# A gated cross-attention block with a mixture of experts: other steps for three V products, the turning of rows and the ranks, and another opening

## The diff under test

The line numbers of the changed kernel are some ten higher on PE and three lower on DVE. What it does:

1. V chunks 5, 6 and 7 of a batch move from the steps 0, 1, 2 of window 0 to the steps 3, 5, 7 (`T_V`), and all three use bank 1.
2. The normed rows of the batch before are turned at (1, 6) and (1, 8) instead of (1, 4) and (1, 7).
3. The ranks move from (2, 15) to (2, 14), and the four slot pieces each one step sooner.
4. In the opening, x is loaded ahead of the rest of the context; the four clears of k2 with their rows of -1 go from POOL to the head of DVE's list; the second half of K uses `psO[0]`, so that it does not wait for the first half's copies; and only head 0's maxima run ahead of batch 0, head 1's four quarters run in its steps (0, 0) to (0, 3). Five small DVE operations (`gate_and_counts`) go to step (0, 4) of batch 0.

```diff
             load_ctx(0)
+            load_x(0)
             for i in range(2):
                 sp.dma_start(ctx_rest0[REST * i:REST * i + REST, :], ctxT[0, P:DC, :]).then_inc(rest0_in, 16)
-            load_x(0)
...
                     nc.gpsimd.memset(q2[i][e][:, 1, :].bitcast(F32), 0.0).then_inc(init, 1)
-                    nc.gpsimd.memset(k2[i][e][:, 1, :].bitcast(F32), 0.0).then_inc(init, 1)
...
-            for i in range(2):
-                for e in range(2):
-                    row = DH * (1 - e)
-                    pool.wait_ge(init, 10 + 2 * i + e)
-                    nc.gpsimd.memset(k2[i][e][row:row + 1, 1, :].bitcast(F32), -1.0).then_inc(init, 1)
...
-                        if w == 0 and t < LAG:
-                            v_out(b, CC - LAG + t)
+                        if w == 0 and t in T_V:
+                            v_out(b, CC - LAG + T_V.index(t))
...
-            act.wait_ge(init, 14)
-            for half in range(KH):
-                k_out(0, 0, half)
+            act.wait_ge(k_clear, 8)
+            act.wait_ge(init, 6)
+            k_out(0, 0, 0)
+            k_out(0, 0, 1, psO[0])
...
-                        if w == 0 and t < LAG:
-                            v_low(b, CC - LAG + t)
+                        if w == 0 and t in T_V:
+                            v_low(b, CC - LAG + T_V.index(t))
+                        if first and w == 0 and t < TT:
+                            row_max(0, 1, t)
+                        if first and w == 0 and t == TT:
+                            gate_and_counts()
...
+            for i in range(2):
+                for e in range(2):
+                    nc.vector.memset(k2[i][e][:, 1, :].bitcast(F32), 0.0).then_inc(k_clear, 1)
+                for e in range(2):
+                    row = DH * (1 - e)
+                    dve.wait_ge(k_clear, 4 * i + 2 + e)
+                    nc.vector.memset(k2[i][e][row:row + 1, 1, :].bitcast(F32), -1.0).then_inc(k_clear, 1)
             layernorm1_stats(0)
...
-            for t in range(2 * TT):
-                if t < CC - LAG:
-                    v_low(0, t)
-                row_max(0, t // TT, t % TT)
...
+            for c in range(CC - LAG):
+                v_low(0, c)
+                if c < TT:
+                    row_max(0, 0, c)
...
                         score_step(b, s)
+                        if first and w == 0 and t < TT:
+                            max_scores(0, 1, t)
...
-            for half in range(KH):
-                k_product(0, 0, half)
+            k_product(0, 0, 0)
+            k_product(0, 0, 1, psO[0])
...
-            for t in range(2 * TT):
-                if t < CC - LAG:
-                    v_product(0, t)
-                max_scores(0, t // TT, t % TT)
+            for t in range(CC - LAG):
+                v_product(0, t)
+                if t < TT:
+                    max_scores(0, 0, t)
...
+T_V = (3, 5, 7)
-B_XT, B_GATE, B_EXP = ((1, 4), (1, 7)), (1, 10), (1, 13)
+B_XT, B_GATE, B_EXP = ((1, 6), (1, 8)), (1, 10), (1, 13)
-B_CT, B_RANK, B_SLOTS = (2, 11), (2, 15), ((3, 0), (3, 1), (3, 2), (3, 3))
+B_CT, B_RANK, B_SLOTS = (2, 11), (2, 14), ((2, 15), (3, 0), (3, 1), (3, 2))
-       ("f", 0): 0, ("f", 1): 1, ("f", 2): 0, ("f", 3): 1} | {("v", c): c % 2 for c in range(CC)}
+       ("f", 0): 0, ("f", 1): 1, ("f", 2): 0, ("f", 3): 1} | {("v", c): c % 2 if c < CC - LAG else 1 for c in range(CC)}
```

More of the change, by code:

```diff
@@ L534, in k_out @@
                     rows = slice(DH * e, DH * e + DH)
-                    nc.scalar.copy(k2[p % 2][e][rows, :, cols], psW[JOB["k", half]][rows, :].unsqueeze(1)
+                    nc.scalar.copy(k2[p % 2][e][rows, :, cols], ps[rows, :].unsqueeze(1)
                                    .broadcast_to([DH, 2, 512])).then_inc(k_sb, 1)
@@ L723, in q_low, with k_low @@
                                             q2[p % 2][e][rows, 0, :].bitcast(F32), ALU.subtract).then_inc(q_lo_ok, 1)
-            def k_low(b, p, half):
+            def k_low(b, p, half, ps=None):
+                ps = psW[JOB["k", half]] if ps is None else ps
                 cols = slice(512 * half, 512 * half + 512)
@@ L729, in k_low @@
                     dve.wait_ge(k_sb, 2 * ((b * PAIRS + p) * KH + half) + e + 1)
-                    nc.vector.tensor_tensor(k2[p % 2][e][other, 0, cols], psW[JOB["k", half]][rows, :],
+                    nc.vector.tensor_tensor(k2[p % 2][e][other, 0, cols], ps[rows, :],
                                             k2[p % 2][e][rows, 0, cols].bitcast(F32), ALU.subtract).then_inc(k_lo_ok, 1)
@@ L862, in add_shared, with gate_and_counts @@
                                                ).then_inc(acc_ok, 1)
+            def gate_and_counts():
+                dve.wait_ge(tanh_ok, 1)
+                nc.vector.tensor_scalar(tgbo[:], tgbo[:], tg[:, 0:1], None, ALU.mult).then_inc(tgbo_ok, 1)
+                dve.wait_ge(init, 2)
+                nc.vector.tensor_copy(count[:], count_i[:]).then_inc(tgbo_ok, 1)
+                dve.wait_ge(tok_ok, 1)
+                nc.vector.tensor_copy(tok[:], tok_i[:]).then_inc(tok_ok, 1)
+                dve.wait_ge(tgbo_ok, 2)
+                nc.vector.tensor_tensor(before[:], count[:, 0:E].unsqueeze(1).broadcast_to([P, E, E]),
+                                        count[:, 0:E].unsqueeze(2).broadcast_to([P, E, E]), ALU.is_lt).then_inc(before_ok, 1)
+                nc.vector.tensor_scalar(cap_base[:], count[:, 0:E], float(CAP), None, ALU.mult).then_inc(before_ok, 1)
+                nc.vector.tensor_scalar(run[:], count[:, 0:E], float(CAP), None, ALU.mult).then_inc(run_ok, 1)
             def element(b, first, last):
@@ L920, in _ @@
             low_part(3, wv1_hi, wv1)
-            dve.wait_ge(init, 14)
-            for half in range(KH):
-                k_low(0, 0, half)
+            dve.wait_ge(init, 6)
+            k_low(0, 0, 0)
+            k_low(0, 0, 1, psO[0])
             q_low(0, 0)
-            for t in range(2 * TT):
-                if t < CC - LAG:
-                    v_low(0, t)
-                row_max(0, t // TT, t % TT)
[L929 to L937, removed]
-            nc.vector.tensor_scalar(cap_base[:], count[:, 0:E], float(CAP), None, ALU.mult).then_inc(before_ok, 1)
-            nc.vector.tensor_scalar(run[:], count[:, 0:E], float(CAP), None, ALU.mult).then_inc(run_ok, 1)
+            for c in range(CC - LAG):
+                v_low(0, c)
+                if c < TT:
+                    row_max(0, 0, c)
             element(0, True, False)
-            dve.wait_ge(init, 21)
+            dve.wait_ge(init, 13)
             with dve.Fori(1, BATCH - 1) as b:
@@ L1235, in element @@
                             pv_step(b - 1, STEPS + s - LAG)
-                        if w == 0 and t < LAG:
-                            v_product(b, CC - LAG + t)
+                        if w == 0 and t in T_V:
+                            v_product(b, CC - LAG + T_V.index(t))
                         if t == T_Q and ahead:
@@ L1281, in _ @@
             pe.wait_ge(late_in, 16 * N_LATE)
-            pe.wait_ge(init, 21)
+            pe.wait_ge(init, 13)
             with pe.Fori(1, BATCH - 1) as b:
```

21 lines of the change are left out of this document (11 added, 10 removed).

## What the kernel has to compute

```python
x = x + tanh(g_xattn) * xattn(layernorm(x), ctx)      # 8 batches, 512 queries, 1024 keys, 8 heads of 64
x = x + tanh(g_ffn)   * moe(layernorm(x))             # 8 experts, top 2, and a shared expert

def xattn(x, ctx):
    q, k, v = x @ Wq, ctx @ Wk, ctx @ Wv
    return softmax(q k^T * 64**-0.5) v @ Wo + bo
def moe(x):
    topk_w, topk_idx = top_k(softmax(x @ gate_w.T), 2)      # weights normed to sum 1
    y = sum over the two experts of topk_w * (relu(x @ w1[e].T + b1[e]) @ w2[e].T + b2[e])
    return y + relu(x @ ws1.T + bs1) @ ws2.T + bs2
```

## The kernel as it stood

| what | value |
|---|---|
| time, median of 3 runs | 1655.19 us (1654.98 to 1656.11) |
| the profiled execution's own time | 1656.05 us |
| its span in the trace | 1654.1 us |
| PE, PEld busy | 94%, 66% |
| DVE, ACT, POOL busy | 54%, 52%, 38% |
| mean granted clock of TensorE | 0.988 of full speed |

### One profiled run, no edit

How to read it: one execution, slowest core, us unless ns; L and a number is a source line. 1 busy time by engine, 2 the same in 40 slices (tenths; PEclk the granted TensorE clock), 3 DMA queues, 4 the chain that set the end, 5 groups by cost and what they waited for, 6 DMA issues and landing times.

```text
span 1654.1 us, 25152 instructions
## 1 busy us (share of the span) xinstructions
PE 1549.2 (94%) x5912; PEld 1083.6 (66%) x5913; DVE 888.2 (54%) x2017; ACT 852.3 (52%) x1510; POOL 621.2 (38%) x564
## 2 busy tenths in 40 slices
PE   3899999999999999999999999999999679999997
PEld 2666676667666667666676676667666447777765
DVE  4567566556754665467456645664563334444443
ACT  3477657556655675567456746665565112222221
POOL 3143333433442334333523343243336334444444
PEclk9999999999999999999999999999999799999999
DMA  4000000100010001000100010010001823333432
GB/s 118 14 13 14 26 14 14 39 26 13 13 39 26 13 13 39 26 13 13 65 7 6 17 61 13 0 32 32 1 1 51 281 91 63 62 64 62 65 62 33
DMA packets 50782, 64.25 MB, mean 39 GB/s; under 512 B 15641, under 2 KB 40354, under 8 KB 50594
## 3 DMA queue, kind: packets, MB, share of 16 engines
q1 hardware_dynamic: 36002, 45.47, 8.9%
q0 software_dynamic: 13440, 16.96, 5.9%
q10 hardware_dynamic: 1280, 1.19, 0.3%
HBM read 40.18 MB, written 24.32 MB: 39 GB/s over the span
## 4 chain that ended last, share of the span: by engine, by line
PE 77%; issue 9%; ACT 8%; DVE 4%; DMA 1%; POOL 1%; ACTq 0%; POOLq 0%; SPq 0%; DVEq 0%
PE psMS L1117 9%; PE bank L1323 8%; PE bank L1339 7%; PE bank L1159 7%; PE bank L1141 5%; PE bank L1142 5%; PE bank L1080 4%; PE bank L1210 4%; PE bank L1126 3%; PE bank L1221 3%; PE bank L1167 3%; PE bank L1164 3%; PE bank L1163 3%; ACT k L535 2%; ACT probs L568 2%
## 5 line engine op out<-in xcount | busy, mean ns | idle before, releaser
L423 POOL TENSOR_TENSOR p_lo<-probs,p_hi 128x512 fp32r<-128x512 f32 x256 | 338.2, 1322 | 711.1 <-PE bank L1159 500.5
L568 ACT ACTIVATE probs<-bank 128x512 f32<-128x512 f32 x512 | 298.1, 598 | 267.3 <-PE bank L1142 253.0
L741 DVE TENSOR_REDUCE mhalf<-psMS 128x1 f32<-128x512 f32 x512 | 329.6, 685 | 142.6 <-PE psMS L1117 141.3
L1141 PE MATMUL bank<-q,k 128*128 128x512 f32 x512 | 265.3, 518 | 4.7 <-ACT probs L568 1.0
L1159 PE MATMUL bank<-probs,v 128*128 128x512 f32 x512 | 261.1, 591 | 0.0
L1117 PE MATMUL psMS<-k,q 128*128 128x512 f32 x512 | 218.5, 502 | 3.3 <-DVE mhalf L741 1.5
L1142 PE MATMUL bank<-q,k 128*128 128x512 f32 x512 | 201.8, 394 | 0.0
L1117 PEld LDWEIGHTS psMS<-k,q 128*128 128x128 f32 x512 | 152.1, 309 | 65.8 <-DVE mhalf L741 22.5
L535 ACT CAST k<-bank 64x1024 fp32r<-64x1024 f32 x128 | 128.8, 1006 | 51.3 <-PE bank L1095 49.7
L570 ACT ACTIVATE p_hi<-bank 128x512 fp32r<-128x512 f32 x256 | 152.9, 597 | 0.0
L1141 PEld LDWEIGHTS bank<-q,k 128*128 128x128 f32 x512 | 97.7, 191 | 77.5 <-issue 40.7
(11 more groups left out here) (187 smaller groups left out, 2241.9 us busy)
## 6 DMA issues: line engine op xcount, KB each, us to landing
xs<-slots_dram SPq DMA_DIRECT2D x72, 130.5 KB, 2.1
ctx_raw<-in_ctxT SPq DMA_DIRECT2D x8, 512.0 KB, 3.6
xin<-in_x SPq DMA_DIRECT2D x8, 512.0 KB, 4.5
x<-in_x SPq DMA_DIRECT2D x8, 512.0 KB, 3.3
out<-x SPq DMA_DIRECT2D x8, 512.0 KB, 2.7
w<-in_w1T SPq DMA_DIRECT2D x8, 512.0 KB, 8.6
w<-in_w2T SPq DMA_DIRECT2D x8, 512.0 KB, 9.6
ctx_raw<-in_ctxT SPq DMA_DIRECT2D x14, 256.0 KB, 3.7
```

The costliest lines, as they stand in the source:

```text
L423: nc.gpsimd.tensor_tensor(p_lo[:, s % 2, :], probs[:, s % NP, :], p_hi[:, s % NP, :].bitcast(F32), ALU.subtract).then_inc(p_lo_ok, 1)
L568: nc.scalar.activation(probs[:, s % NP, :], psS[s % 2][:], ACT.Exp, scale=SCALE).then_inc(exp_done, 1)
L741: nc.vector.reduce_max(mhalf[:, h % 2, half, t:t + 1], psMS[:, 512 * half:512 * half + 512], AX.X).then_inc(mx_done, 1)
L1141: nc.tensor.matmul(psS[s % 2][:], k[:, 0, cols], q[:, 0, :], start=True, stop=False)
```

## On the chip

The kernel now needs 2.6% less time.

The changed kernel takes **1612.1 us** (median of 4 runs, 1611.54 to 1612.98) against 1655.65 of the kernel before beside it: ratio 0.9738, 95% interval 0.9721 to 0.9754. The forecast was 1612, faster. The profiled execution took 1611.54, with a span of 1609.6 us.

The account below looks back on a forecast made before the run. PE works 94% of the span, so time comes off only where PE idles or its clock falls. Terms 18.1 + 11.3 + 1.3 + 9.5 + 2.6 = 42.8 us take the profiled 1656.05 to 1613.2, the median to 1612 us; range 1602 to 1629.

Parts of the forecast that it names:

- Term 1: Window 0, batches 1 to 7: moving V chunks removes the query product's wait for v_lo; 18.1 us, between 8 and 22.
- the first rival: Window 0: one bank holds V back, chunks 6 and 7 wait 3.6 us a batch, 1637 us in all; chance 0.13.
- what would prove me wrong: Waits for v_lo ahead of V's chunks (term 1), run's wait gone (term 3), granted clock falling within window 0 (whole).
- Term 2: Window 1, seven batches: turning rows two steps later removes PE's waits for them, less 0.5 us in all; 11.3 us.
- Term 3: Window 3, six batches: only pos moves ahead of q_low, run stays behind it; 0.22 us each, 1.3 us.
- Term 4: Opening to t = 8 of batch 0: earlier statistics, maxima and first score gain 9.5 us, between 4 and 14.
- Term 5: Batches 3 and 5: both dips of the granted clock go with the query product's wait; 2.6 us, low end 0.
- An opening that gives nothing: Opening: DVE's clears end late and the wait for the row of maxima eats the rest; 1621.5 us, chance 0.13.
- The clock in window 0, the one on the slower side: Window 0: many short waits lower PE's clock, each of seven batches losing up to 9 us; 1693 us, chance 0.03.

Follow-up runs that it names:

- e1: The changed kernel with V chunks back at steps 0, 1, 2 of window 0 on alternating banks: 1640.23 us.
- e6: The changed kernel with ACT copying V chunk 5 ahead of the head's two copies at step 3: 1612.87 us.
- e12: The changed kernel with V chunks at steps 3, 4, 5, a single step apart on the one bank: 1629.57 us.
- e5: The changed kernel with the slot pieces pos and run both at step (2, 15), ahead of Q's low part on DVE: 1604.62 us.
- e8: The changed kernel with the opening's second key half back on the bank of the first: 1616.68 us.
- e2: The changed kernel with V chunks still at steps 3, 5, 7 but on alternating banks: 1624.39 us.
- e10: The changed kernel with two quarters of head 1's maxima ahead of the first score, the other two at t = 0 and 1: 1609.72 us.
- e11: The changed kernel with run ahead of Q's low part, chunk 5 copied first, two quarters of maxima ahead and pair 1's keys cleared on POOL: 1599.40 us.
- e9: The changed kernel with four clears on DVE instead of eight, pair 1's key tiles cleared by POOL: 1614.71 us.

## Review

### Why the prediction came out, point by point

That the median landed on 1612 to a tenth is in part luck. The measured parts add up to 44.9 us at the last score (9.15 + 23.8 + 10.6 + 1.3; 0.4 are lost behind it) against 42.8 forecast: term 1 was too small, terms 2 and 4 too large. The profiled execution came out at 1611.5, not 1613.2; it is the fastest of the four.

**Term 1, V chunks (18.1).** The place was right, the term too small: without the clock window 0 gained about 21 (e1: 2 x 2.5 + 5 x 3.2). In batch 2 the gain at the score of t = 8 is 2.7, as taken; at t = 10 it is 3.14. ACT empties the head earlier now, and DVE's reciprocals end 1.4 us behind the start of the maxima of t = 8 instead of 1.6, so that those of t = 9 wait less; that is some 0.3 of the 0.44. **"Two steps of PE work lie between the chunks, and I cost them at nothing" missed**: the first rival is there, at 0.2 us a batch (e6) instead of the 3.6 it was priced at, and it grows to 2.3 when one step is taken away (e12). By the letter of what would prove me wrong, waits for `v_lo` ahead of V's chunks did turn up, in the weight loader's list.

**Term 2, rows (11.3): 10.6**, near by two misses. The gain at t = 9 is 2.0 us a batch, not 1.7: with the wait for `rows` went also that of the second turning for K's low part (`PE bank L1174 <- DVE k L730: 1.6, 7, 0.3` in the list before). Then the same reciprocals, the other way round, take 0.5 back. Timeline of the changed kernel, batch 1, window 1:

```profile
226.47 2.58 DVE L759 RECIPROCAL rden<-denp 128x128 f32<-128x128 f32 x3
...
229.08 2.10 DVE L738 TENSOR_REDUCE mhalf<-psMS 128x1 f32<-128x512 f32 x3
...
229.82 0.31 PEld L1128 LDWEIGHTS psMS<-k,q 128*128 128x128 f32 x1 [0.89 <-DVE mhalf L738]
```

PE reaches the maxima of t = 9 before DVE is through its reciprocals, and by the score of t = 10 1.47 of the 2.0 us are left. That DVE is late next was named; 0.5 us in all seven batches was too little, as it was 0.5 in each of six.

**Term 3, ranks (1.3): 1.3**, and e5 shows the reason by doing what the change did not: with `run` itself ahead of `q_low` 9.1 us go.

**Term 4, opening (9.5): 9.15**, out of misses that cancel. The first maxima came at 29.4, not 30.9: the normalisation fell to 2.38, not 3.0, and PE and ACT gained 4.2 behind it, not 3.5. From there to the first score it took 12.2 us, not 10.9, with the clock at 0.50 for about 3 us and the DMA at 2.1; in e8, with the clock at 1.00, it took 11.1. The clears ended at 9.96 (about 10.0 was said). The end of 9.8 estimated from the Trainium skill's page "VectorE: DVE Perf Modes", section "Zero memsets can be issued as uint32 (trn2)", comes near too: the starts of the clears lie 1.07 to 1.19 us apart, its estimate is 1.07, while a row itself is 0.91 long. To t = 8 it took 20.7, not 20.0. The 20.6 of before held a stretch of low clock (50 to 53 us) that the prediction did not see, so that the new order, without one, is longer there rather than shorter. The products that wait behind `q_low` are the third quarter's, not the second's. Of the opening's parts only K's bank was taken back by itself (e8); what x first, the clears on DVE and the later maxima of head 1 are worth each was not measured alone.

**Term 5, clock (2.6): about 2.8.** Both dips of the batches went, and e1 brings dips back with the wait, in three of seven batches. What the term did not see is the opening, where three idle times of over 2 us remain: there the clock fell once in the profiled execution and two or three times in most of the other kernels' (once in e2, e10 and e11). Five kernels that do the same in batch 0's window 0 lose 2.5 us or more there by it, which no order of instructions explains.

**The other rivals.** An opening that gives nothing falls by e8 and the table. The clock in window 0, the one on the slower side, falls as well: chunk 6's short wait for its bank left the granted clock up. The Trainium skill's page "TensorE: Matmul & The Clock Gate", section "A second HAM failure mode: psum-queue depth-cycling", had spoken for it; in the batches no run here shows that swing, and the dips there came behind single waits of 2 us and more. The opening of the kernel before has one dip that looks like it: 0.56 from 50 to 53 us, ahead of which PE had waited 0.81, 0.33 and 0.34 us for maxima and never longer than 1.03 since 29 us. The prediction, which had only the short waits for exponentials in view, missed it.

### What to carry to other kernels

A wait ahead of a product is removed by taking away the one that used its bank just before, and the move pays in full only if two uses of the new bank lie further apart than their copies take. Before an instruction is moved, look which operation on its engine it must get past: `run` gained 0.2 us a batch behind Q's low part, and 1.5 more once it stood ahead of it (e5). A gain measured between corresponding instructions, stretch by stretch, shows what a median hides, here 2.5 us of clock in the opening that came and went.

### What the runs showed of the hardware

A clear of one row of 1024 takes DVE 0.91 us, as long as one of 128 rows. The normalisation's four pieces, 1.38 us in the batches, took 3.68 where POOL made its clears beside them all the time, 2.38 beside clears that end half way, and 3.18 in e9, beside pair 1's. The Trainium skill's page "SBUF — State Buffer", section "Who interferes with whom", tells that such an operation can take the ports that DVE shares with POOL, and that the one issued first blocks the other. The rows fit that, as four pieces at 0.92 each keep pace with POOL's clears of 0.95; that the ports are the cause is not shown. PE's list of waits understated each of e5's six by 0.25 us, and the weight loader's overstated (e6: 0.79 for a loss of 0.23).
